# Seven-product block multiplication started at tiles 2 and 4 instead of 8 and 9, with the attention branch of tiles 0 to 7 made in tiles 8 to 15

**Profile.** One profiled execution on the slowest core, in us unless ns is written; L12 is line 12 of the kernel. 1 busy time (PEld: TensorE's weight loads), 2 busy tenths in 40 slices (PEclk: granted clock), 3 DMA queues, 4 the chain that ended last, 5 costly groups with the idle time before them and its releaser, 6 DMA issues.

```text
span 1777.6 us, 28962 instructions; the slowest of 8 cores (1770.4 to 1777.6 us)
## 1 busy us (share of the span) xinstructions
PE 1737.9 (98%) x9671; PEld 998.3 (56%) x9671; DVE 1130.8 (64%) x1503; ACT 757.0 (43%) x1134; POOL 570.1 (32%) x529
## 2 busy tenths in 40 slices
PE   6999999999999999999999999999999999999998
PEld 4554445445454454544544449486675849586673
DVE  7556457364545558456657987767667676767666
ACT  5874114124053250431513417455372727456370
POOL 4700134100211214100002343634444353534543
PEclk9999999999999999999999999999999999999999
DMA  9856454676333416338440262645637273554523
GB/s 291 224 154 209 128 161 166 156 216 158 130 107 107 166 35 178 108 88 240 106 119 36 82 125 67 144 98 135 123 93 145 61 171 79 143 96 137 91 83 71
DMA packets 123657, 232.35 MB, mean 131 GB/s; under 512 B 66821, under 2 KB 67030, under 8 KB 123514
## 3 DMA queue, kind: packets, MB, share of 16 engines
q1 hardware_dynamic: 102842, 171.63, 34.7%
q0 software_dynamic: 20672, 58.87, 14.3%
HBM read 158.12 MB, written 57.67 MB: 121 GB/s over the span
## 4 chain that ended last, share of the span: by engine, by line
PE 79%; DVE 5%; DMA 5%; DVEq 3%; POOL 3%; issue 2%; SPq 1%; ACT 1%; ACTq 1%; POOLq 0%
PE K L832 23%; PE K L816 22%; PE K L913 19%; PE K L839 13%; DMA wreg<-w2t 3%; DVE wreg L1205 2%; DVEq L1378 1%; DVEq L1324 1%; DMA x1buf<-x 1%; POOL pring L619 1%; POOL rstd L594 1%; DVE sa L1252 1%; DMA wreg<-opwz 1%; POOL pring L610 1%; PE K L1008 1%
## 5 line engine op out<-in xcount | busy, mean ns | idle before, releaser
L816 PE MATMUL K<-xn_a,s1T 128*128 128x512 bf16 x2048 | 452.8, 380 | 6.3 <-ACT s1T L1758 2.9
L832 PE MATMUL K<-s2T,g 128*128 128x512 fp8e4 x1856 | 403.8, 379 | 0.0
L1769 ACT ACTIVATE g<-K,b1c_s,alpha 128x512 bf16<-128x512 f32 x288 | 221.9, 775 | 375.6 <-PE K L816 367.6
L816 PEld LDWEIGHTS K<-xn_a,s1T 128*128 128x128 fp8e4 x2048 | 231.4, 113 | 217.8 <-issue 9.6
L832 PEld LDWEIGHTS K<-s2T,g 128*128 128x128 bf16 x1856 | 181.0, 98 | 219.4 <-issue 3.2
L1874 ACT ACTIVATE g<-K,b1c_s,alpha 128x256 bf16<-128x256 f32 x448 | 217.2, 566 | 187.2 <-DVE K L1286 130.3
L839 PE MATMUL K<-s2T,g 128*128 128x512 fp8e4 x1024 | 231.3, 381 | 2.4 <-DVE u2f L1379 2.4
L619 POOL TENSOR_TENSOR pring<-pring,preb 128x1024 f32<-128x1024 f32 x48 | 119.4, 2487 | 160.0 <-DVE preb L1513 160.0
L839 PEld LDWEIGHTS K<-s2T,g 128*128 128x128 bf16 x1024 | 100.3, 98 | 118.6 <-issue 5.4
L584 POOL TENSOR_TENSOR stt<-ve,konst 128x1 f32<-128x1 f32 x64 | 85.1, 1330 | 240.6 <-DVE ve L1154 240.6
L913 PE MATMUL K<-xn_a,s1T 128*128 128x256 bf16 x1344 | 158.4, 273 | 2.1 <-ACT u3s L1884 2.1
(11 more groups left out here) (230 smaller groups left out, 2103.4 us busy)
## 6 DMA issues: line engine op xcount, KB each, us to landing
pring<-x SPq DMA_DIRECT2D x107, 512.0 KB, 3.7
xbr<-x SPq DMA_DIRECT2D x56, 512.0 KB, 6.3
wreg<-opwz SPq DMA_DIRECT2D x64, 384.0 KB, 5.1
out<-pring POOLq DMA_DIRECT2D x47, 512.0 KB, 4.7
wreg<-w2t SPq DMA_DIRECT2D x32, 512.0 KB, 5.4
out<-zbuf POOLq DMA_DIRECT2D x24, 512.0 KB, 3.3
wreg<-w1t SPq DMA_DIRECT2D x16, 512.0 KB, 7.7
zbuf<-x SPq DMA_DIRECT2D x16, 512.0 KB, 4.5
```

The costliest lines, as they stand in the source:

```text
L816: mm = t_.matmul(bank[:, :], s1v[:, m, :, c], src[:, 512 * c: 512 * (c + 1)], start=(c == 0), stop=(c == 7))
L832: mm = t_.matmul(bank[:, :], gsrc[:, 512 * k + 128 * j: 512 * k + 128 * (j + 1)], s2T[:, D * k + 512 * hf: D * k + 512 * (hf + 1)], start= ...
L1769: s.activation(g_of(t)[:, 512 * m: 512 * (m + 1)], KB[q % 3][:, :], AF.Gelu, bias=b1c[:, m: m + 1], scale=alpha1[:, m: m + 1]).then_inc(ac ...
```

**Starting point.**

- median of 3 runs: 1782.82 us (1779.75 to 1808.11)
- the profiled execution's own time: 1779.36 us
- its span, slowest core (all: 1770.4 to 1777.6): 1777.6 us
- mean granted TensorE clock of the cores: 0.996 to 0.999
- TensorE matmul busy: 1737.9 us (98%)
- VectorE busy: 1130.8 us (64%)
- ScalarE busy: 757.0 us (43%)
- GpSimd busy: 570.1 us (32%)
- TensorE's share of the chain that ended last: 79%

**Computes.**

```python
xn  = (x - mean(x)) / sqrt(var(x) + 1e-5)                  # over D = 1024; x: 16 x 4096 x 1024
# attention branch
h   = mean(xn, axis=1)                                      # mean over the 4096 rows of a batch entry
om  = upper triangle of 64x64 filled with h @ omega_proj_w.T + omega_proj_b   # 2016 parameters
om  = om - om.T;  G = I + om + om@om/2 + om@om@om/6
lie = (xn[:, :, :64] @ G) @ omega_out_w.T + omega_out_b
vi  = h @ vq_proj_in_w.T + vq_proj_in_b                     # nearest of 256 codes by cosine
vq  = codebook[argmax(...)] @ vq_proj_out_w.T + vq_proj_out_b
z   = xn + omega_mix * lie + vq_mix * vq
z   = z * rsqrt(mean(z*z) + 1e-6) * norm_w
# feed-forward: bw = mean(|w|, axis=1) * sign(w), for w1 (4096 x 1024) and w2 (1024 x 4096)
y   = gelu(xn @ bw1.T + b1) @ bw2.T + b2
out = x + z + y
```

**Change tried.**

- The second product goes by seven from tile 2 (`W0`), the first from tile 4 (`F0`). The sums of sign blocks are made by VectorE in tiles 1 to 4 instead of 5 to 9.
- The attention branch of tiles 0 to 7 is made block by block in tiles 8 to 15 (`Z0`): eight blocks a tile. The 64 head columns of tiles 0 to 7 go to DRAM and come back for it; their branch is added to the output with accumulating stores.
- Statistics and mean: the ring of loaded blocks has two slots instead of three. In tile 1, in the first product from tile 4 and in the second from tile 2 on, GpSimd multiplies and adds a block into the mean (`add_rows`); in the plain first products of tiles 2 and 3 VectorE still does it. Statistics now run to tile 6.
- The mean is read from PSUM and not copied to SBUF. The parameter rows are packed as 16 loads of 128 rows instead of 32 of 96, through a ring of two slots instead of four, and each is multiplied in two halves; the chain runs inside the second product of tiles 4 and 7.

```diff
-NDEF = 4
 LAG = 7
-NOP = 35
-W0 = 8
-F0 = W0 + 1
+NOP = 19
+W0 = 2
+F0 = 4
+Z0 = 8
 NP = 8
 
-PREP_O = {1: (8, 16), 2: (28, 32), 3: (32, 40), 4: (43, 51), 5: (54, 62)}
-PREP_H = {2: (16, 28), 4: (40, 43), 5: (51, 54), 6: (62, 64)}
-
-
-MEAN_AT = {2: 5, 6: 1}
-TTR_O = {(2, 6): (0, 3), (2, 7): (3, 6), (3, 0): (30, 33),
-         (6, 2): (0, 3), (6, 3): (3, 6), (6, 4): (6, 9), (6, 5): (9, 12), (6, 6): (12, 15), (6, 7): (15, 18)}
-TTR_H = {3: (6, 30), 7: (18, 33)}
-CHAIN_AT = {3: 1, 7: 1}
-
-XN_W0 = {0: 0, 9: 1, 19: 2}
-SQ_W0 = {7: 0, 16: 1, 26: 2}
-LIE_W0 = {2: 0, 11: 1, 21: 2}
+STAT_1 = (8, 16)
+STAT_PLAIN = {2: (16, 23), 3: (27, 35)}
+STAT_FIRST = {4: {5: 37, 6: 38, 7: 39}, 5: {1: 44, 2: 45, 3: 46, 4: 47, 5: 48, 6: 49, 7: 50},
+              6: {1: 57, 2: 58, 3: 59, 4: 60, 5: 61, 6: 62, 7: 63}}
+STAT_SECOND = {2: {0: 23, 2: 24, 6: 25, 9: 26}, 3: {2: 35, 9: 36}, 4: {0: 40, 2: 41, 8: 42, 10: 43},
+               5: {0: 51, 2: 52, 5: 53, 6: 54, 7: 55, 9: 56}}
+TTR_PLAIN = (0, 8)
+TTR_FIRST = {4: {1: (13, 14), 2: (14, 15), 3: (15, 16), 4: (16, 17)},
+             7: {1: (7, 8), 2: (8, 9), 3: (9, 10), 4: (10, 11), 5: (11, 12), 6: (12, 13), 7: (13, 14)}}
+TTR_SECOND = {3: {0: (8, 9), 1: (9, 10), 5: (10, 11), 6: (11, 12), 7: (12, 13)},
+              6: {3: (0, 1), 5: (1, 2), 6: (2, 3), 7: (3, 5), 9: (5, 7)},
+              7: {0: (14, 16), 1: (16, 17)}}
+CHAIN_IN = (4, 7)
+CHAIN_BEHIND = {5: 0, 7: 1, 8: 2, 9: 3, 11: 4}
+CHAIN_AT = {3: 0, 5: 1, 6: 2, 7: 3, 9: 4}
...
 def blocks_of(t):
-    own = [(t, j) for j in ((0, 2, 1, 3) if t >= W0 else range(4))]
-    if t < W0:
-        return own
-    late = [((2 * (t - W0) + i) // 4, (2 * (t - W0) + i) % 4) for i in range(2)]
+    own = [(t, j) for j in (0, 2, 1, 3)]
+    late = [(t - Z0, j) for j in range(4)]
     return own[:2] + late + own[2:] if t == NTILE - 1 else own + late
...
-        return pring[:, D * (g % 3): D * (g % 3 + 1)]
+        e = g if g < 3 else g % 2
+        return pring[:, D * e: D * (e + 1)]
...
     def op_ring(e):
-        return wslot(e)
+        return wreg[:, D * (2 + e % 2): D * (3 + e % 2)]
...
         def prep_load(g):
-            if 8 <= g < 11:
-                sy.wait_ge(pool_acc, 8)
-            elif g >= 11:
-                sy.wait_ge(dve_acc, g - 10)
+            if 8 <= g < 10:
+                sy.wait_ge(acc_done, 8)
+            elif g >= 10:
+                sy.wait_ge(acc_done, g - 1)
             sy.dma_start(out=pslot(g), in_=x_h[128 * g: 128 * (g + 1), :]).then_inc(p_landed(g)[0], 16)
...
         def add_rows(gg):
-            g.drain()
-            if gg == 0:
-                g.tensor_scalar(acc[:], pslot(gg), stt[:, rc(gg): rc(gg) + 1], None, ALU.mult).then_inc(pool_acc, 1)
-            else:
-                g.tensor_scalar(pslot(gg), pslot(gg), stt[:, rc(gg): rc(gg) + 1], None, ALU.mult)
-                g.drain()
-                g.tensor_tensor(acc[:], acc[:], pslot(gg), ALU.add).then_inc(pool_acc, 1)
+            g.wait_ge(pool_rs, gg + 1)
+            if gg >= 1:
+                g.wait_ge(acc_done, gg)
+            if gg % 32 == 0:
+                g.tensor_scalar(acc[:], pslot(gg), stt[:, rc(gg): rc(gg) + 1], None, ALU.mult).then_inc(acc_done, 1)
+            else:
+                g.tensor_scalar(pslot(gg), pslot(gg), stt[:, rc(gg): rc(gg) + 1], None, ALU.mult).then_inc(pool_mk, 1)
+                made["rows"] += 1
+                g.wait_ge(pool_mk, made["rows"])
+                g.tensor_tensor(acc[:], acc[:], pslot(gg), ALU.add).then_inc(acc_done, 1)
...
+            if t in STAT_FIRST:
+                for gg in STAT_FIRST[t].values():
+                    rs(gg)
+                    add_rows(gg)
+            stat_in_second(t, 0)
+            store_y(t, 0)
+            stat_in_second(t, 2)
...
+        def store_head(t):
+            if t >= F0:
+                g.wait_ge(act_xh, t - F0 + 1)
+                src = xh[0:64, :]
...
+            g.dma_start(out=xhs_h[64 * t: 64 * (t + 1), :], in_=src).then_inc(st_xh, 16)
...
             for m in range(32):
                 if t == 2 and m < 3:
                     t_.wait_ge(dve_ev, 6)
+                elif m < 3:
+                    t_.wait_ge(dve_w, NSTEP * (t - 1 - W0) + 11)
                 h1(t, m)
-                if NDEF <= t < W0 and m in LIE_AT:
-                    lie(t, LIE_AT[m])
-                if t == W0 and m in LIE_W0:
-                    lie(*blocks_of(t)[LIE_W0[m]])
-            if t == W0:
-                second_by_seven(t)
...
+        def in_second(t, x):
+
+            if t == 2 and x in (1, 3, 5, 7):
+                for p in range(x - 1, x + 1):
+                    weight_sum(2, p)
+            if t == 3 and x in (0, 2):
+                weight_sum(3, x)
+                weight_sum(3, x + 1)
+            if t == 6 and x == 1:
+                hsum(1)
+            if x in STAT_SECOND.get(t, ()):
+                stats(STAT_SECOND[t][x])
+            if x in TTR_SECOND.get(t, ()):
+                for i in range(*TTR_SECOND[t][x]):
+                    ttr(t // 6, i)
+            if t in CHAIN_IN:
+                if x == 2:
+                    params(t // 6)
+                if x in CHAIN_AT:
+                    chain(t // 6, CHAIN_AT[x])
+
+        def in_first(t, p):
+
+            if t == F0 and p in (1, 2, 3, 4):
+                weight_sum(3, 3 + p)
+            if p in STAT_FIRST.get(t, ()):
+                stats(STAT_FIRST[t][p])
+            if p in TTR_FIRST.get(t, ()):
+                for i in range(*TTR_FIRST[t][p]):
+                    ttr(t // 6, i)
...
         def ttr(b, i):
             e = NOP * b + i
             r = op_ring(e)
-            v.wait_ge(ld_op[e % 4], 16 * (e // 4 + 1))
-            n = 96 if i < 32 else 64
-            dst = P[:, i: i + 1] if i < 32 else vqc[:, 0:1]
-            v.scalar_tensor_tensor(r[0:n, :], r[0:n, :], 1.0, acc[0:n, :], ALU.mult, ALU.mult,
-                                   accum_out=dst).then_inc(dve_ttr, 1)
+            v.wait_ge(ld_op[e % 2], 16 * (e // 2 + 1))
+            v.wait_ge(pe_g1, b + 1)
+            n = 128 if i < 16 else 64
+            lo = P[:, i: i + 1] if i < 16 else vqc[:, 0:1]
+            hi = P2[:, i: i + 1] if i < 16 else vqc2[:, 0:1]
+            v.scalar_tensor_tensor(r[0:n, 0:512], r[0:n, 0:512], 1.0 / L, KB[5][0:n, :], ALU.mult, ALU.mult,
+                                   accum_out=lo)
+            v.scalar_tensor_tensor(r[0:n, 512:D], r[0:n, 512:D], 1.0 / L, KB[6][0:n, :], ALU.mult, ALU.mult,
+                                   accum_out=hi).then_inc(dve_ttr, 1)
...
+        for u in range(8):
+            ev(7 + u)
+            stats(STAT_1[0] + u)
+            if 1 <= u < 5:
+                sign_sum(1, u - 1)
+            if u == 4:
+                v.wait_ge(st[0], 16)
+                v.wait_ge(st[1], 16)
+            if u >= 4:
+                sign_sum(3, u - 4)
+        ev(15)
+
+        stats_and_sum(STAT_PLAIN[2][0], STAT_PLAIN[2][0] + 3)
+        for j in range(4):
+            v.wait_ge(st[j], 32)
+        for c in range(4):
+            sign_sum(2, c)
         v.drain()
-        add_z(8 * W0 - 1)
-        blocks = blocks_of(W0)
-        sign_sum(2, 2)
-        sign_sum(2, 3)
-        v.drain()
-        pre(ZN[blocks[0]])
         for c in range(4):
             sign_sum(4, c)
-        branch(*blocks[0])
-        for j in range(4):
-            v.wait_ge(st[j], 16 * W0)
         for p in range(NP):
             weight_sum(1, p)
+        stats_and_sum(STAT_PLAIN[2][0] + 3, STAT_PLAIN[2][1])
         v.drain()
-        pre(ZN[blocks[1]])
+        first_sums(2, 0)
+        first_sums(2, 1)
+        second_by_seven(2)
+
+        stats_and_sum(STAT_PLAIN[3][0], 32)
+        hsum(0)
+        cb_norm()
         for p in range(NP):
-            weight_sum(2, p)
-        v.drain()
-        branch(*blocks[1])
-        pre(ZN[blocks[2]])
-        for p in range(NP):
-            if p == 4:
-                first_sums(W0, 0)
             weight_sum(4, p)
-        first_sums(W0, 1)
-        v.wait_ge(pe_h1, 32 * F0)
-        second_by_seven(W0)
+        cb_norm_inv()
+        for i in range(*TTR_PLAIN):
+            ttr(0, i)
+        stats_and_sum(32, STAT_PLAIN[3][1])
+        first_sums(3, 0)
+        first_sums(3, 1)
+        second_by_seven(3)
         for t in range(F0, NTILE):
             first_by_seven(t)
             second_by_seven(t)
```

More of the change, by code:

```diff
@@ L82, in z_order @@
     order = []
-    for t in range(NDEF, NTILE):
+    for t in range(Z0, NTILE):
         order += blocks_of(t)
@@ L301, in build_program @@
     st = [sem(f"st{j}") for j in range(4)]
-    st_x = [sem(f"st_x{i}") for i in range(2)]
+    st_x = [sem(f"st_x{i}") for i in range(3)]
+    st_xh = sem("st_xh")
     st_y = {k: sem(f"st_y_{k}") for k in ("a0", "a1", "u", "s0", "s1", "p")}
@@ L494, in sync_prog, with op_upto @@
+        def op_upto(b, i):
+            last = NOP * b + min(i, NOP - 1)
+            for e in range(issued["op"], last + 1):
+                op_load(e)
```

(197 more changed lines are left out.)

685 lines of the change are left out of this document (318 added, 367 removed).

**Estimate beforehand.** TensorE was taken to bound every stage touched. A gross gain near 70 us less about 37 us given back was put at 33 to 45 us gained: 1741 us, range 1712 to 1768.

**Effect.** The kernel now needs 10.7% more time.

The change makes the kernel slower: 1973.1 us median against 1781.3 us, a ratio of 1.107 (95% interval 1.104 to 1.110).

A forecast was written before the change was run, and what follows sets the result against it.

The forecast's parts named there:

- The matmul time taken out: TensorE, tiles 2 to 8: products by seven and branch pairs moved away take off about 70 us.
- the branch pairs that come back: Tiles 8 to 15: the sixteen branch pairs moved out of earlier tiles add about 7 us there.
- The cost of feeding the early tiles: First products of tiles 2 and 3: VectorE's work and two-slot loads cost 25 us of stalls for the two.
- GpSimd's pace in tiles 5 and 6: GpSimd needs over 7 us a block while VectorE asks for one every 6.1 us: 5 us a tile.
- the chain: The chain run inside the second product costs a few more us.
- Little lost in tiles 8 to 15: Eight blocks a tile later leave VectorE and GpSimd below three quarters busy, so little is lost there.
- The way to the other side that was named: Two slots and in-order GpSimd stall VectorE 10 to 13 us in each of tiles 1 to 7: about 1800 us.

**Why the prediction was wrong.**

A time of 1741 us was forecast, 33 to 45 us gained; 192 us were lost. Point by point:

- **The matmul time taken out: right.** The forecast put a product by seven at about 49 us against 55.3 us plain, some 70 us in all. By seven, 168 matmuls of the first product take the same 18.34 us as before, and a formerly plain tile went from 114.4 to 104.0 us. Its sum is loose: it takes 11.7 to 13 us off each of tiles 4 to 7, where its own figures give 14.5 (112.3 less twice 48.9 us); the 7 us for the branch pairs that come back are then made good by stalls that it did not size. Without the statistics' loads the kernel reaches tile 8's second product at 987.1 us, 26 us ahead of the kernel before, in spite of the waits that are left.
- **The cost of feeding the early tiles: right mechanism, mis-sized.** The forecast said that two slots put a load between blocks, and took 25 us for tiles 2 and 3, 10 us for GpSimd's pace in tiles 5 and 6, and a few for the chain. With only the loads of the statistics taken away the kernel gained 77 us. TensorE's waits in tiles 2 and 3 alone are 39.9 us, since VectorE needs 6.9 us a block there against 3.3 us with three slots. In the first chain the loads cost it 12.1 us for a parameter row that stands behind them in SyncE's queue, and 9.1 us for late parameter sums. Each gap adds slow matmuls.
- **Little lost in tiles 8 to 15: wrong, and this is the step that turned the sign.** The forecast gave the eight blocks a tile no term in its sum. It was argued from the engines' busy shares, with VectorE and GpSimd below three quarters. They are: 78.0 and 58.7 us of 119.8. Yet the late period rose from 100.4 to 119.5 us, and 145.6 of the 194.5 us were lost from tile 8's second product on.
- **The way to the other side that was named** (stalls in tiles 1 to 7 up to 1800 us) was only the smaller part of what came: 49 us net up to tile 8, or some 75 us from the statistics' loads.

The main cause, then, is what eight blocks a tile and their loads do to tiles 8 to 15, 19 us in a typical one, and it is not one wait but three parts that stand behind one another in engines that work in order:

1. The head columns of the old tiles, kept in SBUF before and read back from DRAM now, and the rows of the fifth block are asked for behind the transposes of the next tile. TensorE waited 57.0 us in 8 times for the first. With six blocks a tile, as before, the period was 110.7 us with these loads late and 106.3 us with them early (means of the cores).
2. The two extra blocks: 119.5 us with eight, 111 us with six, or 8.5 us a tile. Of a period with eight blocks, 5 us came back when a single bias addition of GpSimd's, 2.9 us long, was cut to one column: while it ran, a subtraction of VectorE's took 3.66 us instead of 0.68. The Trainium skill, page "SBUF — State Buffer", section "Who interferes with whom", says that a VectorE instruction with two SBUF inputs contends with a GpSimd instruction that reads SBUF, over a port pair that is locked exclusively; the trace agrees, with 0.68 and 3.66 us, and VectorE's sums with one input in PSUM kept their 0.68 us beside GpSimd.
3. The rest, some 5 us a tile, is left with six blocks and the loads early: two row sums take 6.3 us together where 2.4 would do, beside two more of GpSimd's additions. That was seen in the trace and not tried, so this part is argued.

Gaps of TensorE also lowered its granted clock: right behind a wait of 8.7 us for the head columns it was 0.50, so 1.2 instead of 2.4 GHz, and sixteen matmuls took 5.81 instead of 3.62 us. The Trainium skill names the same two levels in "TensorE: Matmul & The Clock Gate", section "What's actually happening"; the trace agrees, with 0.50 here and 1.00 in the stretches without a gap. With extra matmuls through that wait, the clock behind it was 1.00 and the late period 1.5 us shorter in the mean of the cores; the kernel's time did not move measurably. Over the whole span TensorE was busy at the lower clock for 132.3 us against 5.7 us before, by an estimate from these two figures some 63 us of matmul time added. That is about what the seven-product form took out, and why TensorE's busy time is the same as before (1734.9 against 1737.9 us) though it has less to do: the forecast let gaps cost only their length.

What stays open: the wait on the parameter sums in the second chain (11.6 us); the last tile's period, 27.4 us longer where the others are 16 to 20; and the rest of the late tiles. With the loads early, the one bias addition cut and the statistics' loads away the kernel took 1824.9 us, and its late period was still 108.6 us.

**What to carry to other kernels.**

When work is moved into a stage that is full on one engine, busy shares of the others do not show that it fits (65% and 49% here, and 19 us lost): walk through one tile of the stage in order, and for each new load write down which instruction is ahead of it in its queue, when its data is wanted and who stands behind that. Check for each new GpSimd instruction what VectorE runs beside it, and price a gap of TensorE at its length and the slow matmuls behind it. When a wait is taken away, measure the stage's period and not that wait: here 55 us of a wait went and 31 us of time.

**What the runs showed of the hardware.**

- VectorE's instructions with both inputs in SBUF were held by GpSimd's 1024-column additions: 0.68 to 3.66 us (bf16 subtraction), 1.22 to 3.80 us (row sums), also with fp32 inputs (0.69 to 2.22 us). Each of these ended 0.5 to 1.1 us after the addition, so it was held until the addition's end. With the addition cut to one column, the subtraction took 677 to 684 ns in all 12 tiles.
- After a gap of 8.7 us on TensorE, sixteen matmuls took 5.81 us, after one of 3.2 us 5.30 us, and 3.62 us without a gap.
- A load of 16 KB, queued right behind two transposes and two loads of 512 KB, landed after 9.2 and 9.4 us in two tiles looked at, against 3.1 us for the quickest of its kind; asked for ahead of them it still took 4.5 us in the median.
